# SyncE's order of issue: the shift transfers ahead of z's stores and of the stack loads

### What is the reference?

```python
x_origin, x_emap, x_lbp = jnp.split(x, 3, axis=1)          # 64 x 250 x 64 each
out_oe = cross_attn(jnp.concatenate((x_origin, x_emap), axis=0))   # side 0
out_ol = cross_attn(jnp.concatenate((x_origin, x_lbp), axis=0))    # side 1
# in cross_attn: layer norm, q, k, v, then for each of 8 heads of 8 columns
dots = jnp.einsum('bhid,bhjd->bhij', q, k) * scale          # 250 x 250
attn = jax.nn.softmax(dots, axis=-1)
out = jnp.einsum('bhij,bhjd->bhid', attn, v)
h = out_oe + out_ol
h = h + _L0_attn_ref(_layernorm(h), ...)
h = h + _L0_ffn_ref(_layernorm(h), ...)
```

### What was edited?

It changes the order of SyncE's program and nothing else. Side 1's shift loads stand right behind side 1's shift store, ahead of the wait for z's high part and its three stores; before, they stood behind these stores. Side 0's shift store and loads stand ahead of the waits for z's stores and of the four stack loads; before, they stood behind the stack loads.

```diff
                 if on("C"):
                     shift_store(1, c)
+                    shift_load(1, c, (k - 3) % BUFS)
                 if on("A"):
                     wait(sp, z_high, a + 1)
                     store_part(0, slice(0, 3), slice(2, 5), high_stored)
-                if on("C"):
-                    shift_load(1, c, (k - 3) % BUFS)
-                if on("A"):
                     wait(sp, z_mid, a + 1)
                     store_part(1, slice(3, 6, 2), slice(1, 6, 4), mid_stored)
                     wait(sp, z_low, a + 1)
...
                 if on("N") and has_next(n):
                     wait(sp, ln1["centered"], n + 1)
                     load_x(n + 1)
+                if on("B"):
+                    shift_store(0, b)
+                    shift_load(0, b, (k - 2) % BUFS)
                 if on("A"):
                     wait(sp, high_stored, a * (16 * HIGH_DMAS) + 16 * HIGH_DMAS)
                     wait(sp, mid_stored, a * (16 * MID_DMAS) + 16 * MID_DMAS)
...
                         sp.dma_start(k_stack[ka][rows].rearrange("p s g c -> p s (g c)"), k_terms[par]).then_inc(stacks_loaded, 16)
-                if on("B"):
-                    shift_store(0, b)
-                    shift_load(0, b, (k - 2) % BUFS)
-
```

### What did one profiled run look like?

The page is one execution under the profiler, slowest core; times in us unless marked ns, Lnnn a source line. Parts: engine busy times, 40 slices in busy tenths (PEclk is TensorE's granted clock), DMA queues, the critical chain, the costliest instruction groups (busy, mean ns, idle before and its releaser), DMA issues.

```text
span 1383.7 us, 41656 instructions
## 1 busy us (share of the span) xinstructions
PE 1229.0 (89%) x14235; PEld 837.5 (61%) x14235; DVE 946.6 (68%) x1974; ACT 902.3 (65%) x1679; POOL 798.8 (58%) x1860
## 2 busy tenths in 40 slices
PE   3688989899999999999999989998999999989975
PEld 1245666566666666666666666666666666656654
DVE  3457767777777777777777777777767776766621
ACT  1146667676777667777767776776777667767641
POOL 2245666566656666666665666666656665656321
PEclk9799999999999999999999999999999999999985
DMA  3333344334434343434343433343434343433100
GB/s 55 70 73 74 63 75 84 63 77 71 84 63 76 72 84 65 78 69 84 68 76 67 84 65 76 70 84 66 78 67 84 66 78 67 84 65 68 33 6 6
DMA packets 222595, 94.69 MB, mean 68 GB/s; under 512 B 170932, under 2 KB 222389, under 8 KB 222554
## 3 DMA queue, kind: packets, MB, share of 16 engines
q1 hardware_dynamic: 222554, 94.16, 37.4%
HBM read 51.60 MB, written 42.50 MB: 68 GB/s over the span
## 4 chain that ended last, share of the span: by engine, by line
DMA 44%; PE 22%; SPq 16%; issue 9%; POOL 4%; DVE 3%; ACT 1%; POOLq 0%; ACTq 0%; DVEq 0%
DMA zd<-z_parts 22%; DMA shift_parts<-sh_rows 14%; DMA q_stack<-shift_parts 8%; SPq L291 6%; PE exp_bank L394 4%; SPq L343 3%; POOL z_parts L1060 3%; SPq L342 3%; PE max_bank L379 3%; PE o_bank L408 2%; PE m L457 2%; DVE z_rest L899 2%; PE m L456 2%; SPq L327 2%; PE m L430 1%
## 5 line engine op out<-in xcount | busy, mean ns | idle before, releaser
L873 DVE TENSOR_REDUCE neg_max<-max_bank 125x4 f32<-125x1000 f32 x512 | 613.9, 1199 | 281.7 <-PE max_bank L379 273.3
L682 ACT ACTIVATE probs<-exp_bank 125x1000 f32<-125x1000 f32 x512 | 514.9, 1006 | 96.1 <-PE exp_bank L394 82.8
L394 PE MATMUL exp_bank<-q_stack,k_stack 51*125 51x250 bf16 (+1 forms) x2048 | 214.8, 288 | 91.7 <-DMA q_stack<-shift_parts 89.8
L408 PE MATMUL o_bank<-probs,v_aug 125*32 125x250 f32 x4096 | 273.1, 384 | 0.0
L379 PE MATMUL max_bank<-k_stack,q_stack 48*125 48x250 bf16 x2048 | 202.3, 275 | 7.5 <-DMA k_stack<-zd 5.7
L394 PEld LDWEIGHTS exp_bank<-q_stack,k_stack 51*125 51x125 bf16 (+1 forms) x2048 | 105.3, 133 | 144.6 <-DMA q_stack<-shift_parts 87.6
L1024 POOL TENSOR_TENSOR st<-st,minus_half 125x2 f32<-125x2 f32 (+1 forms) x192 | 175.0, 912 | 15.1
L408 PEld LDWEIGHTS o_bank<-probs,v_aug 125*32 125x32 f32 x4096 | 108.1, 110 | 82.8 <-issue 34.7
L1081 POOL TENSOR_TENSOR h1b<-h,bo_sb 125x130 f32<-125x130 f32 x64 | 29.6, 462 | 179.3 <-DVE h L954 176.9
L379 PEld LDWEIGHTS max_bank<-k_stack,q_stack 48*125 48x125 bf16 x2048 | 115.8, 134 | 25.8 <-DVE neg_max L873 7.5
L693 ACT ACTIVATE hidden<-m 128x500 f32<-128x500 f32 x128 | 75.2, 588 | 80.1 <-PE m L430 80.1
(11 more groups left out here) (139 smaller groups left out, 2096.5 us busy)
## 6 DMA issues: line engine op xcount, KB each, us to landing
k_stack<-zd SPq DMA_DIRECT2D x128, 187.5 KB, 3.5
zd<-z_parts SPq DMA_DIRECT2D x192, 93.8 KB, 3.9
zd<-z_parts SPq DMA_DIRECT2D x256, 62.5 KB
x_in<-x SPq DMA_DIRECT2D x64, 187.5 KB
q_stack<-zd SPq DMA_DIRECT2D x128, 93.8 KB, 3.0
q_stack<-shift_parts SPq DMA_DIRECT2D x256, 5.9 KB
out<-y_sb SPq DMA_DIRECT2D x64, 62.5 KB
shift_parts<-sh_rows SPq DMA_DIRECT2D x128, 11.7 KB, 2.7
```

Source lines behind the costliest of these rows:

```text
L394: last = pe.matmul(exp_bank[0:P, par, kt * NT:(kt + 1) * NT], k_stack[k][at:at + rows, side, pair, kt * P:(kt + 1) * P], q_stack[k][at:at ...
L408: last = pe.matmul(o_bank[32 * j:32 * j + 32, side * NT:(side + 1) * NT], v_aug[k][:, side * R + kt, head, :], probs[:, head, kt, :], star ...
L682: act.activation(probs[:, head:head + 2].rearrange("p h k q -> p h (k q)"), exp_bank[0:P, :, 0:R * NT], ACT.Exp, scale=SCALE).then_inc(exp ...
L873: dve.tensor_reduce(neg_max[:, side].rearrange("p r (m g) -> p m r g", g=PAIRS)[:, :, :, pair], max_bank[0:P, :, 0:R * NT].rearrange("p m ...
```

### How long did it take before?

| | us |
|---|---|
| median of three runs (lowest, highest) | 1390.61 (1387.98, 1397.77) |
| the profiled execution's own time | 1385.25 |
| its span in the profile | 1383.7 |
| TensorE busy | 1229.0 (89%) |
| VectorE busy | 946.6 (68%) |
| ScalarE busy | 902.3 (65%) |
| GpSimd busy | 798.8 (58%) |
| idle of TensorE ahead of the second scores (line 394), released by DMA q_stack<-shift_parts | 89.8 |

### Faster or slower?

The kernel now needs 9.7% more time.

The changed kernel takes 1529.32 us (median of four runs, 1521.82 to 1531.82); the kernel before takes 1393.6 us beside it (four runs). The ratio is 1.0968, with a 95% interval of 1.0908 to 1.1028: slower by a tenth.

What follows compares the result with a forecast made beforehand. The prediction took TensorE's work and, where it waits, SyncE's chain as the bound; of about 1.4 us of waits an iteration some 0.5 us is kept, 30 us over 60 iterations, giving 1360 us, between 1318 and 1402.

Steps and rivals of the forecast that it cites:

- Side 1's wait of 1.10 us: TensorE's wait for shift_parts ahead of side 1's first scores; with loads right behind their store, the 1.10 us should go.
- z's stores are issued 0.9 us later: In SyncE's order z's stores start after side 1's loads, so the last is issued about 0.9 us later.
- Side 0's store and loads cost the stack loads about 1.0 us: The stack loads follow side 0's loads in SyncE's order, which was to delay them about 1.0 us more.
- The sum: k_stack lands near 717.5, wanted near 716.5; of about 1.4 us an iteration 0.5 is kept, 30 us over 60.
- The stacks become the last wait: TensorE, freed of its shift waits, would wait last for k_stack, landing near 717.5 us but wanted near 716.5.
- The way to the other side: Side 0's store queues behind z's late writes, SyncE stands, stack loads slip 2.5 to 3 us: about 1405 us; slower 0.18.

### Why was the prediction wrong?

The forecast was 1360 us, faster by two per cent; the kernel took 1529, slower by 9.7%. SyncE issues all transfers in the order of its program. The main cause: the new order makes it stand on the landing of two small stores (shift_parts<-sh_rows, 11.7 KB each) with work behind it that sets the pace. It stands on side 1's store with z's stores (zd<-z_parts) behind, and on side 0's store with the stack loads (q_stack<-zd and k_stack<-zd) behind. Measured on one chip where the kernel takes 1462.0 us against 1328.4, the stack loads go out 4.17 us later in the iteration than before, and an iteration lasts 20.97 us in place of 18.58. With only side 0's two loads moved back behind the stack loads, so that SyncE does not stand there, the loss was gone (ratio 0.989).

- **Side 1's wait of 1.10 us would go, and be gained.** It went, and the kernel was slower all the same. In the old order the pace is set by a cycle that does not run through it: z's stores, their landing, the stack loads, side 0's store and loads, the next scores. The prediction named this cycle and still counted the wait as won. With side 1's half of the change alone that wait was gone and the kernel was 8.0% slower.
- **z's stores are issued 0.9 us later.** This was read from the last store, and right for it (0.81 us). But the stack loads, which wait for z's landing, kept their distance from the first store, some 9.3 us in both orders, and that one starts 1.6 us later: 1.0 us for the stand on side 1's store, the rest for the issue of its loads. With nothing but this stand put into the old order, the kernel was 5.7% slower.
- **Side 0's store and loads cost the stack loads about 1.0 us.** This is the step that failed worst: they cost 2.56. The issue of the two loads alone is 0.81, so the prediction left next to nothing for the time by which the store lands after z. It landed behind what was queued ahead of it, x's load too: SyncE issues side 0's loads 11.04 us behind z's first store, where the stack loads, waiting for z alone, went out 9.29 us behind it. That is the other 1.75 us. An earlier store did not help: with matmuls that nobody reads put into TensorE's wait it went out 9.4 us behind side 1's store in every iteration (10.2 in the mean without them, on another chip), and its loads still followed z's first store by 11.1 us in the mean. With two thirds of x's load left out, that distance was 9.7 us and the loss 4.2% in place of 10.05%.
- **The sum.** 1.61 for z's first store, 1.75 and 0.81 make the 4.17 us; the prediction had 1.9. From the last stack load to the next iteration's side 1 store, 7.64 us became 5.86, which gives 1.78 back, as side 0's transfers no longer come last. That leaves 2.39 us in the iterations shown and 2.26 in the mean of 13 and 14 iterations. The mean times some 56 to 60 iterations (64 batches, less the ends of the pipeline) is 127 to 136 us; measured on that chip were 133.6. With 4.17 in place of 1.9 us the prediction's own sum would have come to about 1500 us (an estimate: 2.27 us more in 60 iterations, on top of 1360), so the size of this delay is most of what it missed.
- **The stacks become the last wait.** Right: the wait for k_stack<-zd, 148.5 us in 64 cases, replaced 89.8 us of waits for the shifts, and the chain of waits now runs through k_stack's landing, TensorE's work and side 0's store.
- **The way to the other side.** The prediction gave slower by over 1% a chance of 0.18. It named the mechanism, a small store that queues behind late writes with SyncE standing on it, and gave it a delay of 2.5 to 3 us and 1405 us; the delay was 4.2 us and the time 1529. The chance was too low: the trace before already showed a shift store that took 3.45 us to land behind the stack loads, and in the new order x's load is among the transfers ahead of it.
- **What was not named: the clock.** Waits of 1.10 and 0.59 us in an iteration became one of 2.28 or 3.19 us, and the granted clock stood at half for 3 to 6 us in the six cases looked at; TensorE's busy time grew by 92 us. Part of that reached the end. With matmuls that nobody reads put into the wait, the clock returned to 0.976 and the loss was 7.9% in place of 9.7 to 10.05% on two other chips; with side 1's half alone, holding the clock gave back nothing that can be told (7.8% against 8.0%, on two chips). How much more than two points it costs in the whole change stays open, since the added matmuls may themselves have been late.

The two halves were not one cost each. Side 1's half alone lost 8.0%, side 0's half alone 2.0%. Yet with only side 0's two loads put back behind the stack loads, and side 1's half and side 0's early store kept, the kernel was 1.1% faster than before (0.6 to 1.6): then the stack loads travel together with side 0's store, and side 0's loads go out 3.3 us earlier than with side 1's half alone. What z's later start still costs there is not shown, as the early store was not run with side 1's transfers in their old place.

### What carries over to other kernels?

In a queue that issues in order, a transfer that depends on the landing of another holds all that stands behind it for the whole round trip (1.37 and 3.46 us here): issue the store early, put independent issues behind it, and the dependent load last. Before moving a transfer to end a wait, follow the chain of waits once around the loop: a wait that the cycle did not run through was no gain here. And a small store landed here behind what was queued ahead of it, so its time is to be read with that queue ahead of it.

### What did the runs show of the hardware?

- The landing of z's eight stores kept its distance from the first issue and not from the last: the stack loads that wait for it went out 9.29 us behind the first store when the first six came as two groups of three, and 9.39 us when they came in one burst (9.24 us in the mean of some 50 iterations for both), though the last store was 4.88 us ahead of them in the one case and 5.77 in the other.
- A store of 11.7 KB landed in 1.37 us at the start of an iteration, and in 3.71 us in the mean of 48 iterations where it went out behind z's stores, y's store and x's load, issued 2.57 us after the last of these. The Trainium skill, "DMA: Bandwidth & Descriptors", section "Queues, rings and completion order", says that each DMA engine takes descriptors in the order of its ring; the shorter landing of 2.14 us with a third of x's load agrees with that.
- In the two iterations of the changed kernel shown, the granted clock fell to half during idle stretches of TensorE of 3.19 and 2.28 us and was back at full some 6 us after them. Elsewhere in that trace it fell later: after an idle 3.14 us that ended at 906.31 it stood at half from about 908.5 to 911.8. In an iteration of the kernel before with idle stretches of 1.10 and 0.59 us it stayed at full.
- The kernel before took 1393.6 us on the first chip and 1328.4 on another. An iteration lasted 19.71 us in the mean on the one and 18.92 on the other, and all of the 0.79 us lay between z's first store and the first stack load: 10.03 against 9.24 us.
